# Key-value state from a Gram matrix instead of a v projection, with the residual and the bias written by DMA

### What does this kernel compute?

```python
xn = layernorm(x)
q, k, v = heads(xn @ wq.T), heads(xn @ wk.T), heads(xn @ wv.T)
qf, kf = elu(q) + 1, elu(k) + 1
denom = sum(qf * sum_over_tokens(kf)) + 1e-6
kv = einsum('bhsd,bhse->bhde', kf, v)                 # 64 x 64 per head
attn = merge(einsum('bhse', qf @ kv) / denom) @ wo.T + bo
xr, xk = mixes of xn with xn of the token before (mu_r, mu_k)
ffn = sigmoid(xr @ W_r.T) * (square(relu(xk @ W_k.T)) @ W_v.T)
y = x + attn + ffn
```

### What was edited?

The sum over the tokens is taken before the multiplication by wv: kf^T v = kf^T (xn wv^T), so a matrix G = xn^T kf (1024 x 1024) is added up over a sequence, and wv is multiplied into the blocks of G that belong to a head pair (`wv_g`, 64 matmuls of 128 columns for each sequence). G is made in segments of four groups: 16 units of four matmuls each, spread over the four groups that follow (`gram`), and VectorE adds each unit from PSUM to a float32 copy in SBUF (`sum_g`). The copies of v fall away; the evacuation of the transposes goes from VectorE to ScalarE. x goes to y by a DMA from DRAM to DRAM in pieces of 512 tokens, and the bias is added to y by an accumulating DMA of 512 tokens at a time, on the queue that also adds the outputs. The weights wr and wvf are loaded at the end of stage 1, into the room of wk and wv. The wk load starts when the third group of x is there, and the first three groups are projected together. Mixes of the first tile move to the end of stage 1 and to the q part. Half of the copies of the second M go to ScalarE.

```diff
-        def kv(gg):
-            for pr in range(NCH):
-                m = e.matmul(PS[4 + pr // 4][:, (pr % 4) * 128:(pr % 4 + 1) * 128],
-                             v_tm[p][:, pr * 128:(pr + 1) * 128], kf_tm[pk][:, pr * 128:(pr + 1) * 128], ...
+        def gram(seg, n):
+            if n == 0:
+                e.wait_ge(vKF, 2 * NSEG * (seg + 1))
+            b, i, h = bank_g("G", seg, n), n // 2, n % 2
+            for j in range(NSEG):
+                gg = NSEG * seg + j
+                m = e.matmul(b[:, :], xn_tm[gg % NXN][:, i * 128:(i + 1) * 128],
+                             kf_tm[gg % NKF][:, h * 512:(h + 1) * 512], start=(j == 0), stop=(j == NSEG - 1))
+            m.then_inc(pG, 1)
+        def wv_g(s, b, bank):
+            if b == 0:
+                e.wait_ge(vG, 16 * (NG // NSEG) * (s + 1))
+                e.wait_ge(dW["wv"], 128)
+            for c in range(NCH):
+                for i in range(4):
+                    pr = 4 * b + i
+                    m = e.matmul(bank[:, i * 128:(i + 1) * 128], WT["wv"][:, c, pr * 128:(pr + 1) * 128],
+                                 G_bf[s][:, c, pr * 128:(pr + 1) * 128], ...
         for gg in range(FIRST, NGG):
             for h in range(2):
                 e.wait_ge(vKF, 2 * (gg - 1) + h + 1)
-                proj(gg, "wk", bank_k(gg) + h, h, pK)
+                proj_k(gg, h)
-            for h in range(2):
-                e.wait_ge(vV, 2 * (gg - 1) + h + 1)
-                proj(gg, "wv", bank_v(gg) + h, h, pV)
-            kv(gg - 1)
+            for i in range(4):
+                gram((gg - FIRST) // NSEG, 4 * ((gg - FIRST) % NSEG) + i)
+            if gg == NG + NSEG:
+                for b in range(2):
+                    wv_g(0, b, bank_g("W", 0, b))
+        for n in range(16):
+            gram(NGG // NSEG - 1, n)
 # VectorE
-        def vcopy(gg, h):
-            e.tensor_copy(v_tm[gg % 2][:, h * 512:(h + 1) * 512], PS[bank_v(gg) + h][:, :]).then_inc(vV, 1)
+        def sum_g(n):
+            e.wait_ge(pG, n + 1)
+            if seg % (NG // NSEG) == 0:
+                e.tensor_copy(acc, p[:, :]).then_inc(vG, 1)
+            elif last:
+                e.tensor_tensor(G_bf[s][:, i, h * 512:(h + 1) * 512], p[:, :], acc, ALU.add).then_inc(vG, 1)
+            else:
+                e.tensor_tensor(acc, p[:, :], acc, ALU.add).then_inc(vG, 1)
 # GpSimd
-            e.tensor_tensor(x_tm[gg % NX], x_tm[gg % NX], bo_bc, ALU.add).then_inc(gXB, 1)
-            e.dma_start(y_h[gg // NG, (gg % NG) * 128:(gg % NG + 1) * 128, :], x_tm[gg % NX]
-                        ).then_inc(dYB[gg % NX], 16)
+        def bias_y(ti):
+            e.wait_ge(dXY[ti], 16)
+            e.dma_start(y_h[ti // NT, lo:lo + TT, :].rearrange("(g p) c -> p g c", p=128),
+                        bo_bc.unsqueeze(1).to_broadcast([128, 4, C]), accum_op=ALU.add
+                        ).then_inc(dBY[ti % 2], 16)
         for gg in range(NGG):
             e.wait_ge(vY, 2 * (gg + 1))
+            if gg % 4 == 0:
+                e.wait_ge(dBY[ti % 2], 16 * (ti // 2 + 1))
             e.dma_start(y_h[gg // NG, (gg % NG) * 128:(gg % NG + 1) * 128, :], yt[gg % 2],
                         accum_op=ALU.add).then_inc(dY[gg % 2], 16)
+            if gg % 4 == 0 and ti + 1 < NTILE:
+                bias_y(ti + 1)
 # SyncE
+        def base_y(ti):
+            e.dma_start(y_h[ti // NT, lo:lo + TT, :], x_h[ti // NT, lo:lo + TT, :]).then_inc(dXY[ti], 16)
```

More of the change, by code:

```diff
@@ L13 @@
 SBUF_LO, SBUF_HI = 16576, 229344
-NX = 5
-NKF = 4
+NX = 3
+NXN = 10
+NKF = 8
 FIRST = 4
+NSEG = 4
 NR = 6
@@ L38, with g_units @@
                    ("kf", 7): (5, 6, 7)}
+def g_units(S, NGG):
+    order = []
+    for gg in range(FIRST, NGG + NSEG):
+        order += [("G", (gg - FIRST) // NSEG, 4 * ((gg - FIRST) % NSEG) + i) for i in range(4)]
+        if gg < NGG and gg % (NGG // S) == NSEG and gg > NSEG:
+            order += [("W", gg // (NGG // S) - 1, b) for b in range(2)]
+    return order
 def banks67(S, NT):
@@ L50, in banks67 @@
                 order += [("M", ti // NT, 2 * u[1]), ("M", ti // NT, 2 * u[1] + 1)]
+            if ti == 0 and u == ("q", 1):
+                order += [("W", S - 1, 0), ("W", S - 1, 1)]
             if u in after:
@@ L84, in sb @@
         return nc.alloc_sbuf_tensor_at(name, list(shape), dtype, offset=off).ap()
-    WT = {n: sb("WT_" + n, [128, NCH, 1024], BF16) for n in ("wq", "wo", "wr", "wkf", "wvf")}
+    WT = {n: sb("WT_" + n, [128, NCH, 1024], BF16) for n in ("wq", "wo", "wkf", "wk", "wv")}
+    WT["wr"], WT["wvf"] = WT["wk"], WT["wv"]
+    off_m = (cur[0] + 63) & ~63
     M = sb("M", [128, NCH, 1024], BF16)
     XF = [sb("XF%d" % i, [128, NCH, 528], BF16) for i in range(2)]
-    rT = [sb("rT%d" % i, [128, 512], F32) for i in range(2)]
@@ L90, in build @@
     eT = [sb("eT%d" % i, [128, 512], F32) for i in range(2)]
+    diff2 = sb("diff2", [128, 512], F32)
     kvT = sb("kvT", [128, NCH, 128], BF16)
-    km = [sb("km%d" % s, [128, NCH, 128], BF16) for s in range(S)]
+    km0 = sb("km0", [128, NCH, 128], BF16)
     identsb = sb("identsb", [128, 128], BF16)
[L94 to L98, removed]
@@ L109, in build @@
[L109 to L114, removed]
-    ks = sb("ks", [128, C], F32)
+    mur_sb = sb("mur_sb", [128, NCH], F32, 32)
+    muk_sb = sb("muk_sb", [128, NCH], F32, 32)
+    epsln = sb("epsln", [128, 1], F32, 32)
@@ new lines, in build @@
+    epsden = sb("epsden", [128, 1], F32, 32)
+    ones = sb("ones", [128, 1], F32, 32)
+    warm = sb("warm", [128, 1], F32, 32)
+    st6 = [sb("st6_%d" % i, [128, 12], F32, 32) for i in range(4)]
+    mv = [sb("mv%d" % i, [128, 2], F32, 32) for i in range(4)]
+    lnv = [sb("lnv%d" % i, [128, 1], F32, 32) for i in range(4)]
+    rstd = [sb("rstd%d" % i, [128, 1], F32, 32) for i in range(4)]
+    nmr = [sb("nmr%d" % i, [128, 1], F32, 32) for i in range(4)]
+    base = (cur[0] + 63) & ~63
+    cur[0] = base
@@ L116, in build @@
+    G_acc = sb("G_acc", [128, NCH, 1024], F32)
+    xn_tm = [sb("xn_tm%d" % i, [128, C], BF16) for i in range(NXN)]
+    kf_tm = [sb("kf_tm%d" % i, [128, C], BF16) for i in range(NKF)]
+    x_tm = [sb("x_tm%d" % i, [128, C], F32) for i in range(NX)]
+    ks = sb("ks", [128, C], F32)
+    assert S == 2
+    cur[0] = off_m
+    G_bf = [sb("G_bf0", [128, NCH, 1024], BF16)]
+    cur[0] = base + 40960
+    G_bf.append(sb("G_bf1", [128, NCH, 1024], BF16))
     cur[0] = base
-    xr = [sb("xr%d" % i, [128, NCH, 512], BF16) for i in range(2)]
@@ L118, in build @@
-    xk = [sb("xk%d" % i, [128, NCH, 512], BF16) for i in range(2)]
-    diff = [sb("diff%d" % i, [128, 512], F32) for i in range(3)]
+    xr0 = sb("xr0", [128, NCH, 512], BF16)
     qm = sb("qm", [128, NCH, 512], BF16)
-    k_act = sb("k_act", [128, NCH, 512], BF16)
     rl = [sb("rl%d" % i, [128, 512], F32) for i in range(2)]
@@ L126, in build @@
     u = [sb("u%d" % i, [128, 512], F32) for i in range(3)]
-    yt = [sb("yt%d" % i, [128, C], F32) for i in range(2)]
+    assert cur[0] <= base + 32768
+    cur[0] = base + 32768
+    k_act = sb("k_act", [128, NCH, 512], BF16)
+    xk1 = sb("xk1", [128, NCH, 512], BF16)
+    xr1 = sb("xr1", [128, NCH, 512], BF16)
+    assert cur[0] == base + 57344
+    yt = [sb("yt%d" % i, [128, C], F32) for i in range(2)]
+    bo_bc = sb("bo_bc", [128, C], F32)
+    assert cur[0] == base + 69632
+    diff = [sb("diff%d" % i, [128, 512], F32) for i in range(2)] + [diff2]
+    xk0 = sb("xk0", [128, NCH, 512], BF16)
+    assert cur[0] == base + 81920
+    km = [km0, sb("km1", [128, NCH, 128], BF16)]
+    xr, xk = [xr0, xr1], [xk0, xk1]
     PS = [nc.alloc_psum_tensor("B%d" % i, [128, 512], F32).ap() for i in range(8)]
@@ L161, in bank_k, with transposed @@
         return {1: 2, 2: 4}.get(gg, 0)
[L163 to L168, removed]
+    XFV = FIRST + 1
+    def transposed(e, gg):
+        if gg < XFV:
+            e.wait_ge(vXF, gg + 1)
+        else:
+            e.wait_ge(aXF, gg - XFV + 1)
     def sync_prog(e):
@@ L181, in sync_prog @@
         load_x(2)
-        load_x(3)
-        e.dma_start(bo_bc, bo_h.to_broadcast([128, C])).then_inc(dC, 16)
-        load_x(4)
         e.dma_start(mur_sb, mur_h).then_inc(dMU, 16)
         e.dma_start(muk_sb, muk_h).then_inc(dMU, 16)
-        for gg in range(5, NGG):
+        for gg in range(3, NGG):
             load_x(gg)
[L189 to L197, removed]
+            if 38 <= gg < 62 and gg % 4 == 0:
+                base_y((gg - 38) // 4)
+        e.wait_ge(pK, 2 * NGG - 8)
+        e.wait_ge(dXN[0], 16 * (NTILE // 2))
+        e.dma_start(XF[0][:, :, 16:528], xnT_h[0]).then_inc(dXF[0], 16)
+        e.wait_ge(pK, 2 * NGG)
+        e.wait_ge(dXN[1], 16 * (NTILE // 2))
+        e.dma_start(XF[1][:, :, 16:528], xnT_h[1]).then_inc(dXF[1], 16)
+        e.wait_ge(pG, NGU)
+        e.wait_ge(gKS, NGG)
+        e.dma_start(bo_bc, bo_h.to_broadcast([128, C])).then_inc(dBO, 16)
+        for ti in range(2, NTILE):
+            e.wait_ge(pQ, 8 * (ti - 1))
+            e.wait_ge(vEDGE, ti)
```

(221 more changed lines are left out.)

180 lines of the change are left out of this document (80 added, 100 removed).

### What does the profiler show before the change?

One profiled execution on the slowest core, in us unless ns is written; L12 is line 12 of the kernel. 1 busy time (PEld: TensorE's weight loads), 2 busy tenths in 40 slices (PEclk: granted clock), 3 DMA queues, 4 the chain that ended last, 5 costly groups with the idle time before them and its releaser, 6 DMA issues.

```text
span 1707.6 us, 26122 instructions; the slowest of 8 cores (1701.6 to 1707.6 us)
## 1 busy us (share of the span) xinstructions
PE 1656.5 (97%) x8384; PEld 780.4 (46%) x8384; DVE 966.4 (57%) x1658; ACT 762.6 (45%) x1265; POOL 394.7 (23%) x289
## 2 busy tenths in 40 slices
PE   3999999999999899999999999989999999999997
PEld 1455555555554344444444444434444444444443
DVE  3556566656565655555555645565565555646552
ACT  2455545555554434516345163433615436254360
POOL 2667665766673000000000000000000000000000
PEclk9999999999999899999999999999999999999999
DMA  9579894444442031231321313212131221312113
GB/s 197 173 206 225 229 263 164 155 178 161 161 167 105 25 50 43 33 62 38 50 48 28 62 38 50 50 25 50 26 74 38 38 50 26 74 38 38 26 26 50
DMA packets 51221, 151.15 MB, mean 89 GB/s; under 512 B 4240, under 2 KB 20624, under 8 KB 50448
## 3 DMA queue, kind: packets, MB, share of 16 engines
q0 software_dynamic: 24656, 98.58, 25.5%
q1 hardware_dynamic: 26432, 50.90, 9.7%
HBM read 80.26 MB, written 83.89 MB: 96 GB/s over the span
## 4 chain that ended last, share of the span: by engine, by line
PE 94%; DVE 2%; DMA 2%; issue 1%; ACT 1%; SPq 0%; DVEq 0%; POOL 0%; ACTq 0%; POOLq 0%
PE B L390 39%; PE B L213 25%; PE B L371 12%; PE B L356 12%; DMA x_tm<-x 2%; PE B L229 2%; PE B L206 2%; PE B L332 2%; PE B L221 1%; DVE diff L532 0%; DVE qm L587 0%; DVE M L569 0%; PE B L242 0%; DVE xk L545 0%; DVE k_act L580 0%
## 5 line engine op out<-in xcount | busy, mean ns | idle before, releaser
L790 POOL DMA_DIRECT2D y<-yt x64 | 54.3, 849 | 1104.1 <-DVE yt L628 1043.0
L752 ACT ACTIVATE rl<-B 128x512 f32<-128x512 f32 x128 | 76.3, 597 | 442.2 <-PE B L390 440.2
L390 PE MATMUL B<-WT_wr,xr 128*128 128x512 bf16 x1024 | 242.6, 380 | 3.5 <-DVE xr L539 3.5
L390 PE MATMUL B<-WT_wvf,k_act 128*128 128x512 bf16 x1024 | 242.7, 380 | 0.2 <-issue 0.2
L390 PE MATMUL B<-M,qm 128*128 128x512 bf16 x1024 | 239.3, 379 | 0.0
L371 PE MATMUL B<-xk,WT_wkf 128*128 128x512 bf16 x1024 | 236.8, 382 | 1.7 <-DVE xk L545 1.7
L356 PE MATMUL B<-XF,WT_wq 128*128 128x512 bf16 x1024 | 227.2, 379 | 0.0
L618 DVE SCALAR_TENSOR_TENSOR u<-rl,B 128x512 f32<-128x512 f32 x128 | 88.0, 687 | 245.2 <-PE B L390 219.3
L213 PE MATMUL B<-WT_wv,XF 128*128 128x512 bf16 x992 | 224.2, 379 | 1.3 <-DVE v_tm L452 1.3
L213 PE MATMUL B<-WT_wk,XF 128*128 128x512 bf16 x992 | 224.2, 379 | 0.0
L770 POOL TENSOR_TENSOR ks<-ks,kf_tm 128x1024 f32<-128x1024 f32 x62 | 131.5, 2121 | 118.8 <-DVE kf_tm L447 118.6
(11 more groups left out here) (65 smaller groups left out, 1722.5 us busy)
## 6 DMA issues: line engine op xcount, KB each, us to landing
x_tm<-x SPq DMA_DIRECT2D x64, 512.0 KB, 3.8
y<-x_tm POOLq DMA_DIRECT2D x64, 512.0 KB, 3.7
y<-yt POOLq DMA_DIRECT2D x64, 512.0 KB, 5.3
xnt<-XF POOLq DMA_DIRECT2D x16, 1024.0 KB, 6.6
XF<-xnt SPq DMA_DIRECT2D x16, 1024.0 KB, 5.5
WT_wk<-wk POOLq DMA_DIRECT2D x4, 512.0 KB, 16.1
WT_wv<-wv POOLq DMA_DIRECT2D x4, 512.0 KB, 31.8
WT_wo<-wo POOLq DMA_DIRECT2D x1, 2048.0 KB, 17.0
```

What stands on the lines that cost most here:

```text
L390: m = e.matmul(b[:, :], src[:, c, lo:lo + 128], w[:, c, h * 512:(h + 1) * 512], start=(c == 0), stop=(c == NCH - 1))
L752: e.activation(th[j % 2], PS[(NU * ti + AT[("r", j)]) % NR][:, :], AF.Tanh, scale=0.5).then_inc(aTH, 1)
L790: e.dma_start(y_h[gg // NG, (gg % NG) * 128:(gg % NG + 1) * 128, :], yt[gg % 2], accum_op=ALU.add).then_inc(dY[gg % 2], 16)
```

### How fast was the old version?

| what | before |
|---|---|
| time, median of 3 runs (lowest to highest) | 1773.64 us (1711.19 to 1792.97) |
| the profiled execution's own time; its span | 1709.18 us; 1707.6 us |
| TensorE matmul busy | 1656.5 us, 97% of the span |
| VectorE, ScalarE, GpSimd busy | 966.4, 762.6, 394.7 us |
| chain of work that ended last | TensorE 94%, VectorE 2%, DMA 2% |
| mean granted TensorE clock, by core | 0.993 to 0.996 |
| moved by DMA | 151.15 MB, mean 89 GB/s |

### Faster or slower?

The edit saved 1.1% of the run time.

| what | before | after |
|---|---|---|
| time, median (lowest to highest), 4 runs each | 1742.41 us (1710.4 to 1792.97) | 1692.72 us (1691.88 to 1693.85) |
| ratio to before, 95% interval | | 0.9891 (0.9877 to 0.9905) |
| span of the profiled execution | 1707.6 us | 1690.4 us |
| TensorE matmul busy | 1656.5 us | 1638.1 us |

Two of before's four runs were over 3% slower than the others; such slower runs, in which a die was granted a lower clock wherever the record lists clocks, are left out of the ratios and of the times of the experiments. Against before's other two runs, 1710.4 and 1711.19 us, the change saves about 18 us, where 40 us were forecast.

What follows compares the result with a forecast made beforehand. TensorE, busy for 97% of the span, was taken to bound the kernel where the change acts. Terms of -29, -11, -3 and +3 us summed to -40 us from 1709 us: 1669 us, range 1645 to 1728 us.

Steps and rivals of the forecast that it cites:

- the matmuls: Stage 1: 512 kv matmuls (39.0 us) go, 128 of wv G put back 9.8 us, G itself worth nothing; -29 us.
- the start: First groups of stage 1: with wv and bias later x comes sooner, though wk waits for the third group; -11 us.
- The passage to stage 2: Before the first gate matmul: the 3.48 us wait should go with the earlier mixes; -3 us.
- x comes sooner: Start of the kernel: x no longer loads alongside wv and the bias, so it arrives earlier; part of the -11 us.
- new waits: End of stage 1: VectorE trades three copies for four additions per group, which should still fit; +3 us allowed.
- The bias additions: Stage 2: each 2 MB addition holds the next outputs about 21 us, but the second output buffer covers it; nothing added.
- the strongest rival: Stage 2: bias additions cost TensorE 6 us in each of 15 tiles, +90 us, 1759 us; slower by over 2%: 0.12.

### Why was the prediction wrong?

It forecast 1669 us and a saving of 40 us; measured were 1692.72 us and a saving of about 18 us. The direction and the reason for the gain held. Two terms of the sum were too large, by 8 us (the matmuls) and 11 us (the start), and one that it put at nothing cost 10 us on TensorE (the traffic to y). The passage to stage 2 gave 7 us more than forecast, which hid a part of these misses; that was luck. Each term by the traces:

- **The matmuls (forecast -29 us; measured -21 us).** The gain of the change is the kv matmuls that it takes off a full TensorE. With 420 of the 512 left out of the kernel before, and five of its weights loaded in small pieces, the kernel took 1684.91 us, 23 us less, at 0.9864 (0.9842 to 0.9886) of its time. The prediction priced a matmul of 128 columns at 0.076 us, from the busy time of a group of rows; but busy time counts the tail in which the next instruction already runs: a row of eight shows 0.61 us, and the next matmul starts after 0.44 to 0.45 us, 0.056 us for each. Net 384 of them (512 of kv less 128 of the product with wv) are 21 us. The steady group of tokens indeed went from 7.80 to 7.36 us, and G cost per matmul what the v projection had cost. The page "TensorE: Matmul & The Clock Gate" of the Trainium skill, section "Back-to-back issue gap", gives about 81 ns for 128 columns in a real kernel and 131 ns for 512; this trace has 56 and 216 ns (16 matmuls of 512 columns in 3.45 us), which agrees with the isolated gap that the same section states; the measurement decides.
- **The start (forecast -11 us; measured none).** The step "x comes sooner" was right, since the first transposes began at 12.56 instead of 15.81 us. But with no wv matmuls to run meanwhile, TensorE waited 3.75 and 3.63 us for kf of the first groups, and the waits up to the fifth group's wk matmuls sum to 27.9 us (12.56, 1.60, 0.94, 1.05, 0.28, 3.16, 3.75, 0.94 and 3.63), where before they sum to 28.9 us (15.81, 3.93, 2.49, 3.43, 1.97, 0.30 and 1.01). That 1 us was taken back at the lower clock level: 16 matmuls took 6.35 and 5.30 us at a granted clock of 0.55 and 0.68, where 16 take 3.62 us later. With the wk load started at once the fifth group began no sooner (50.1 to 53.0 us, against 49.0 to 52.5 us); with the relu ahead of the exponential left out for four groups, in a kernel with the bias addition also moved behind the outputs, it began 2 us sooner in the mean of the cores, where two kernels with the same start differ by 1 us. So the wait for kf is a part of it; the rest was not isolated.
- **The passage to stage 2 (forecast -3 us, with +3 us allowed for new waits; measured about -7 us net).** Before, TensorE waited 1.66 us for xk and 3.48 us for xr, and 16 matmuls after the first wait took 6.03 us instead of 3.62, at a granted clock of 0.59. Both waits are gone, and with shorter waits in the second fold stage 2 is 11 us shorter on the cores that nothing holds up (1158.6 us on core 3, 1166.0 us on the slowest core before, and the 3.6 us of the product of wv and G not counted, which was not there before). The last additions of G cost a wait of 2.56 us and, on core 4, about 2 us at a granted clock of 0.87.
- **The bias additions (forecast: covered by the second output buffer, so nothing; measured 10 us on TensorE of core 4).** This is the step whose mechanism failed. The prediction saw the 2 MB bias addition ahead of the outputs, priced it at 21 us (measured 20 to 25 us) and judged that two output buffers cover it. That held without the copy beside it. It left out that the copy of x to y is issued in the same stretch: with both, an output addition took 8.0 to 8.8 us to land on four of the cores, VectorE waited 51 to 53 us there, and these cores ended about 14 us later. With only the bias addition moved behind the outputs the kernel took 1678.77 us, with only the copy moved it took 1678.48 us, and in both no VectorE waited for y any more. That is 14 us of the kernel's time, 11 us by the ratios to before (0.9891 against 0.9826 and 0.9824); what goes beyond the 10 to 13 us of stage 2 lies before it and stays unexplained. Nor was it the 90 us that the strongest rival gave: on TensorE itself 10 to 13 us arrived, since most of the waiting was hidden behind the six PSUM banks.

On core 4 the terms are -21 for the matmuls, 0 for the start, about +4 for the last sums of G, -11 for the waits at the passage and in the fold, and +10 for the y traffic in stage 2: -18 us by the sum, -17.2 us by the spans (1707.6 to 1690.4).

The main cause of the measured gain is less work on a full TensorE (21 us, shown by leaving kv out). A smoother passage adds 7 us (11 us less the last sums of G, read from the traces alone), and 10 us on TensorE are given back by the copy and the bias addition that share the stretch of the outputs (shown by moving either one).

What the change did with the rest of stage 1 also mattered. With 420 of the 512 kv matmuls left out of the kernel before, and nothing else, only 16 us came off (1691.92 us): x then came late after weight loads of 2 MB, and TensorE waited for it. With these loads in pieces of 256 KB, one for each group, the waits were gone and 23 us came off. The change loads its weights in pieces of 256 and 512 KB, stores no x in stage 1, and has no such wait.

### What carries over to other kernels?

Price a short matmul by the time from start to start in a timeline, not by the busy time of its group. When transfers are moved off a busy stage, list for the new stage which of them are issued within the same few microseconds, and ask whether their sum, not each one, fits the buffers; here moving one of two, the bias addition by about 29 us or the copy by about 47 us, was worth 11 to 14 us. A stage with a full TensorE gives a cut in matmuls back as soon as its loads can no longer keep pace, so look at what is loaded just ahead of the next input, in what sizes and at what pace.

### What did the runs show of the hardware?

Of the cores 0 and 1, 2 and 3, 4 and 5, 6 and 7, exactly one in each pair took about 14 us longer in all four runs of the changed kernel, and not always the same one: cores 1, 2, 4 and 6 in the profiled execution, 0, 2, 5 and 6 in another. In the profiled execution it was, in each pair, the core that came to stage 2 later, by 1.7 to 3.6 us; no run tests whether that decides it. In the same execution the copy of x to y took 20.3 to 20.6 us on these cores and 11.1 to 11.8 us on the others. With either transfer moved, all cores lay within 5 us of each other. "HBM Reference" of the Trainium skill, section "Specifications (TRN2)", says that two cores share the bandwidth of one HBM domain; the pairs seen here fit that. That one core of a pair gets the worse of it is what these runs show, and no run tells at which point of the path they meet.

The copy was issued from SyncE and the additions from GpSimd, and still moving the copy alone brought the output addition from 8.0 to 8.8 us on the long cores back to 5.3 to 6.0 us on all. The Trainium skill's "DMA: Bandwidth & Descriptors", section "Issuing engines are not separate DMA queues", says that both end on the same DMA engines; this change in the output addition agrees.
